# Expert attention on eight cores: gate steps in the step table, a new order of steps, value sums moved to GpSimd, selectors built in the last round

## The chip, the cores and the metric

The kernel runs as one program on the 8 cores of one Trainium2 chip. Two cores share one of four batches; all eight do the same work up to the last stages. The metric is the device time of the slowest core in microseconds (us), and the median of several executions is compared.

## What is computed

Two transformer-like blocks run one after the other on 1024 tokens of width 128. Block 0 is a state-space scan, then an attention whose values and outputs come from experts. Block 1 is a plain causal attention, then an attention with a mixture of experts. The change touches block 0's expert attention, the stage from 475 to about 805 us of the profiled execution:

```python
gates = sigmoid(x @ w_gate)            # 8 heads x 8 experts
sel = argmax(gates, axis=-1)
gm = one_hot(sel, EXPERTS) * gates
values = einsum('bhne,ehdk,bnd->bhnk', gm, value_experts, x)
sim = where(causal, (q * SCALE) @ k.T, -inf)
attn = softmax(sim)
out = attn @ values
out = einsum('bhne,ehkd,bhnk->bhnd', gm, output_experts, out).sum(heads)
```

## The kernel before, in words

**Rounds.** The eight heads are done in four rounds of two (h = 0, 1). A round r has 16 slots u = 2j + h, one for each key block j of 128 keys and each head. `scores(u)` (lines 1485 to 1489, TensorE) writes the scores of block j against all later queries into PSUM banks 2 and 3 (h = 0) or 4 and 5 (h = 1); ScalarE takes the exponential into `Pq` (line 1663, called `e{u}`); GpSimd adds it into `acc` (lines 1739 and 1743, `a{u}`; in the last round VectorE adds those of h = 1, lines 1844 and 1847). `e{u}` waits for `a{u-4}`, as both use one buffer. `weighted(j)` (line 1518, `p{j}`) multiplies exponentials and values. `tail` (line 1530) sums `acc` of the round before, in slot 1.

**Steps.** The softmax needs row maxima ahead of the scores, so while round p runs, the steps of round p + 1 are done between its scores, in an order written by hand in `SLOTS` (three parts for each slot; a trailing "-" means the step belongs to round p itself). A step "qk" projects queries and keys of a head: three matmuls of 512 columns for each half (lines 643 to 645), two copies of each half by ScalarE (lines 1625 and 1626), two subtractions by VectorE (lines 1792 and 1795, the last one of a half is `ql{h}{f}`). A step "x" is one block of scores (line 1464) whose row maximum VectorE takes (line 1808). A step "V" is the value product of one token block c and head h for all eight experts (lines 643 to 645), which VectorE multiplies with the gates (line 1818), and whose eight experts are then added: for odd c by GpSimd in three instructions (`by_pool`, lines 1714 to 1718), for even c by one VectorE reduction (line 1782). "twice" and "dup" are copies by ScalarE (lines 1634 and 1637). "M" (line 1773), "last" (line 1426) and `R` (line 1776) turn the maxima into rows of `QB`; `scores(0)` and `scores(1)` of the round wait for them. Each step takes the PSUM bank that was used longest ago (`bank_turns`): 6 and 7, from slot 8 on also 2 and 4. The products of h = 1 in the opening lie in `vtmp1`, which shares memory with the exponentials, so `e0` of round 0 waits for their sums.

**The opening.** Ahead of round 0 its own steps are done in the order `OPENING` with all eight banks. Among them is "turn": 16 transposing products of the one-hot matrix `g_x` and of `g_m` (lines 1897 and 1900, each two instructions) into banks 6 and 7, and four copies by ScalarE (line 1909). Before it VectorE computes the gates in eight chained instructions (`gates_dve`, lines 1922 to 1936). GpSimd first fills constants (`ones`), rounds weights (`rest_of_weights`, lines 1596 and 1598), and then builds `wide`, the selectors of the output stage, in four multiplications of 64x1024 (line 1698), and `gwide` (line 1702).

**After the rounds** the output stage (lines 1560 to 1573, 1866) uses `wide` and `gwide`; then come the plain attention, whose tables stay, and the last stages.

Of the kernel before, what the change touches and what calls it, by code (L numbers as in the profile page):

```python
# [37 lines left out]
HD = 64  # L38
KR = HD + NT
NE = 8  # L40
# [67 lines left out]
def adaln_kernel(nc, A, out, parts_dram):  # L108
# [5 lines left out]
    with ctx:  # L114
# [259 lines left out]
        gt_pool = steps("gt_pool", ["ones", "wide0", "wide1", "wide2", "wide3", "best"])  # L374
        gt_dve = steps("gt_dve", ["add", "gate", "max", "eq", "prio", "max2", "hot", "gm"])
# [855 lines left out]

        def is_item(what):

            return isinstance(what, tuple) or what[0] == "V"
# [5 lines left out]
        def bank_turns(moe):  # L1240

            turns, holder, age = {}, {}, dict.fromkeys(range(8), -1)

            def take(key, p, banks):
# [5 lines left out]
                holder[at] = evicted(*key[0:2], key[3]), p, key[2]  # L1250
                age[at] = len(turns)
# [15 lines left out]
            return turns  # L1267

        ROUNDS = {True: 4, False: 8}
        TURNS = {moe: bank_turns(moe) for moe in (True, False)}  # L1270
# [52 lines left out]
        def plan_dve(todo, moe):  # L1323

            steps, sums = [], []
            for what, h, r in todo:
                if what in ("dup", "twice", "V", "turn"):
                    continue
                steps += [(what, h, r)] + sums
                if what == CLOSES[moe][h, r]:  # L1330
                    steps.append(("M", h, r))
                sums = [("sum" + what, h, r)] if what[0] == "V" and not by_pool(what) else []
            return steps + sums

        class Attention:

            def __init__(self, tag, moe):
                self.moe, self.n = moe, 4 if moe else 8
                self.dma = [sem(f"{tag}_dma{par}") for par in range(2)]
                def pe_names(todo):  # L1340
                    return sum([[(f"qk{h}0", r), (f"qk{h}1", r)] if what == "qk" else [(f"last{h}" if what == "last" else item_name(h, what), r)]
                                for what, h, r in todo if what not in ("dup", "twice", "turn")], [])

                def dve_names(todo):
                    kinds = {"qk": [f"{w}{{h}}{f}" for f in range(2) for w in ("kl", "ql")], "last": ["R{h}"], "M": ["M{h}"]}
                    return sum([[(n.format(h=h), r) for n in kinds[what]] if what in kinds else [(item_name(h, what), r)]
                                for what, h, r in plan_dve(todo, moe)], [])
# [5 lines left out]
                def pool_names(todo):  # L1353
                    return [(f"{w}{item_name(h, what)}", r) for what, h, r in todo if by_pool(what) for w in "bca"]
# [49 lines left out]
        def att_pe(pe, moe):  # L1404
# [7 lines left out]
            def maxima(todo):  # L1412

                for what, h, r in todo:
# [12 lines left out]
                    elif what not in ("dup", "twice"):  # L1427
                        maxima_item(what, h, r, r % 2)
# [41 lines left out]
            def scores(u, r, par):  # L1470

                j, h = u // 2, u % 2
                if u < 2:
# [18 lines left out]
            def bank_handed_on(at):  # L1492

                held = [(what, h, f) for (what, h, r, f), (b, _, _) in TURNS[moe].items() if b == at and opening(what, h, r)]
                if held:
                    name = evicted(*held[-1])
                    pe.wait_ge(*(S.m_act if name in ("V0", "V1") else S.m_dve).upto(name, 0))

            def opening(what, h, r):

                return (what, h, r) in FIRST[moe]

            def weighted(j, r, par):

                pe.wait_ge(*S.s_act.upto(f"e{2 * j + 1}", r))
                if j == 0:
                    pe.wait_ge(*S.t_act.upto("ln", r - 1))
                    if r == 0:
                        bank_handed_on(0)
                        bank_handed_on(1)  # L1510
                if moe:
                    for h in range(2):
                        pe.wait_ge(*(S.v_pool.upto(f"aV{j}{h}", r) if j % 2 else S.m_dve.upto(f"sumV{j}{h}", r)))
# [99 lines left out]
        def att_act(act, moe):  # L1613
# [36 lines left out]
            def body(r, p, par, behind):  # L1650

                for u in range(2 * NT):
# [5 lines left out]
                    else:  # L1658
                        act.wait_ge(*S.added(12 + u, r - 1))
                        if moe and r == 0:  # L1660
                            for step, _, _ in [step for step in FIRST[moe] if step[0][0] == "V" and step[1] == 1][-2:]:
                                act.wait_ge(*(S.v_pool.upto(f"a{step}1") if by_pool(step) else S.m_dve.upto(f"sum{step}1")))
# [21 lines left out]
        def att_pool(pool, moe):  # L1684

            S = mo if moe else at
            if moe:
# [3 lines left out]
                for r in range(2):  # L1691
                    rest_of_weights(pool, S, r)
                pool.wait_ge(*S.w_pool.upto("lo", 1))
                rows, best = slice(0, NE * 8), slice(NE * 8, NE * 8 + 8)
                for r in range(S.n):
                    shape = [NE * 8, NE, 2, HD]
                    row = ident[rows, 2 * NE * r:2 * NE * r + 2 * NE].rearrange("r (h e) -> r e h", h=2).unsqueeze(3)
                    pool.tensor_tensor(wide[:, r].rearrange("r e (h k) -> r e h k", h=2), row.to_broadcast(shape),
                                       one_col[rows].unsqueeze(2).unsqueeze(3).to_broadcast(shape), ALU.mult
# [927 lines left out]
```

## Time and profile before

| what | value |
|---|---|
| median of 3 executions | 1368.68 us (1368.22 to 1369.15) |
| the profiled execution's own time | 1368.31 us |
| its span, slowest core (core 4) | 1366.8 us |
| the other cores | 1361.7 to 1366.4 us, clock 0.925 to 0.930 |
| TensorE, VectorE, ScalarE, GpSimd busy | 85%, 66%, 48%, 44% of the span |
| first exponential of rounds 0, 1, 2, 3 | 532.2, 581.1, 630.5, 678.8 us |
| last output copy of round 3 | 705.7 us |

Times in rows count from the start of the span. A row's first number is the start, the second the length (of a run of like instructions, from the first start to the last end). A bracket holds the idle time of that engine before the instruction and what ended it. PE is TensorE, PEld its weight loads, DVE VectorE, ACT ScalarE, POOL GpSimd. Half of the granted clock (0.50) is 1.2 GHz, 1.00 is 2.4 GHz.

### The profile page before, as it was taken

To read this page: it belongs to the slowest core of one execution; us is meant where nothing else is said; L and a number is where in the kernel's file an instruction comes from. 1 tells how busy PE (TensorE), PEld (TensorE's weight loads), DVE (VectorE), ACT (ScalarE), POOL (GpSimd) and SP (SyncE) were. 2 spreads that over 40 slices of the span, in tenths; PEclk is the share of its full clock that TensorE was granted. 3 is DMA by queue.
4 is the path that set the end of the run, shared out by engine and by line. 5 is a ranking of instruction groups with operands and counts; after the bars stand their busy time and mean duration, and the time that the engine had idled before them with its cause. 6 is when DMAs were issued, how large, how long until landed. Compare 5 with 4: busy or idle time off the path is not lost.

```text
span 1366.8 us, 20986 instructions; the slowest of 8 cores (1361.7 to 1366.8 us)
## 1 busy us (share of the span) xinstructions
PE 1165.7 (85%) x6008; PEld 664.2 (49%) x6008; DVE 906.1 (66%) x1346; ACT 662.8 (48%) x889; POOL 597.8 (44%) x493
## 2 busy tenths in 40 slices
PE   5769999989998647989989977999999996798767
PEld 2546767666666434555543334555555542122123
DVE  3878888888785368878864446667677634677222
ACT  3446666665655332355330024666666633276623
POOL 7746565655553234866830002666666660000000
PEclk9779999999999768999999998999999998599969
DMA  5000000000000100000000000000000020000000
GB/s 170 14 1 3 3 3 3 3 3 4 3 3 2 39 1 1 21 27 25 1 1 16 28 15 6 7 7 7 7 7 1 1 76 0 1 1 1 1 0 8
DMA packets 8747, 17.80 MB, mean 13 GB/s; under 512 B 3200, under 2 KB 5120, under 8 KB 8096
## 3 DMA queue, kind: packets, MB, share of 16 engines
q1 hardware_dynamic: 8640, 16.47, 3.9%
q8 instruction: 55, 0.90, 0.3%
q14 instruction: 52, 0.43, 0.1%
HBM read 15.81 MB, written 0.66 MB: 12 GB/s over the span
## 4 chain that ended last, share of the span: by engine, by line
PE 56%; DVE 17%; ACT 14%; issue 11%; POOL 1%; DVEq 1%; ACTq 0%; POOLq 0%
PE PS L1518 6%; PE PS L1573 5%; PE PS L1464 4%; PE PS L1485 4%; PE PS L1486 3%; DVE arena L1808 2%; PE PS L2046 2%; PE PS L2068 2%; PE PS L643 2%; PE PS L2032 2%; PE PS L1530 2%; DVE arena L2181 2%; PE PS L722 2%; PE PS L645 2%; PE PS L644 2%
## 5 line engine op out<-in xcount | busy, mean ns | idle before, releaser
L1743 POOL TENSOR_TENSOR arena<-arena 128x896 f32<-128x896 f32 (+6 forms) x154 | 201.1, 1321 | 60.9 <-ACT arena L1663 60.2
L1663 ACT ACTIVATE arena<-PS 128x1024 f32<-128x1024 f32 (+3 forms) x192 | 124.5, 650 | 196.6 <-PE PS L1489 97.3
L1808 DVE TENSOR_REDUCE arena<-PS 128x1 f32<-128x512 f32 (+3 forms) x288 | 150.6, 552 | 71.9 <-PE PS L1467 40.7
L1485 PE MATMUL PS<-QA,KA 128*128 128x512 f32 (+3 forms) x288 | 118.7, 413 | 2.7 <-DVE QB L1776 2.5
L1518 PE MATMUL PS<-arena 128*64 128x512 f32 (+3 forms) x576 | 114.0, 502 | 0.5 <-issue 0.3
L1464 PE MATMUL PS<-KA,QA 128*128 128x512 f32 (+3 forms) x288 | 101.8, 403 | 9.9 <-ACT QA L1634 7.1
L1739 POOL TENSOR_TENSOR arena<-arena,one_col 128x1024 f32<-128x1024 f32 x22 | 41.3, 1893 | 151.2 <-ACT arena L1663 88.3
L2181 DVE TENSOR_REDUCE arena<-PS 128x1 f32<-128x512 f32 x128 | 82.5, 686 | 27.5 <-PE PS L2046 26.7
L1486 PE MATMUL PS<-QB,KB 72*128 72x512 f32 (+3 forms) x288 | 100.7, 351 | 0.0
L1464 PEld LDWEIGHTS PS<-KA,QA 128*128 128x128 f32 x288 | 54.4, 198 | 56.9 <-issue 52.8
L1074 DVE TENSOR_TENSOR arena<-PS,arena 128x512 f32<-128x512 f32 x64 | 44.1, 689 | 55.1 <-PE PS L722 42.4
L1995 POOL TENSOR_TENSOR arena<-arena 128x512 f32<-128x512 f32 x4 | 5.1, 1274 | 172.2 <-ACT arena L2117 172.2
L2136 ACT ACTIVATE arena<-PS 128x1024 f32<-128x1024 f32 x64 | 64.4, 1023 | 26.8 <-PE PS L2057 26.6
L722 PE MATMUL PS<-arena 128*128 128x256 f32 x256 | 70.8, 399 | 7.2 <-ACT arena L907 4.2
L1866 DVE TENSOR_TENSOR arena<-arena,PS 128x1024 f32<-128x1024 f32 x36 | 43.6, 1220 | 46.6 <-PE PS L1562 38.7
L897 ACT ACTIVATE arena<-PS 128x512 f32<-128x512 f32 x64 | 38.1, 595 | 71.6 <-PE PS L710 58.0
L1485 PEld LDWEIGHTS PS<-QA,KA 128*128 128x128 f32 x288 | 57.5, 200 | 25.1 <-issue 23.1
L1573 PE MATMUL PS<-arena 128*128 128x512 f32 x128 | 66.1, 642 | 4.2 <-DVE arena L1866 4.2
L2046 PE MATMUL PS<-arena,scan_w 64*128 64x512 bf16 x128 | 47.9, 433 | 17.4 <-DVE arena L2181 17.2
L1086 DVE SCALAR_TENSOR_TENSOR arena<-arena,PS 64x64 f32<-64x64 f32 x192 | 53.8, 280 | 11.9 <-DVE arena L1086 0.5
L555 POOL TENSOR_TENSOR arena<-arena 128x1024 f32<-128x1024 f32 x16 | 38.0, 2373 | 52.7 <-DVE arena L1053 52.7
L1486 PEld LDWEIGHTS PS<-QB,KB 72*128 72x128 f32 x288 | 55.8, 194 | 2.3
(347 smaller groups left out, 2828.2 us busy)
## 6 DMA issues: line engine op xcount, KB each, us to landing
scan_w<-in_proj SPq DMA_DIRECT2D x3, 1024.0 KB, 13.7
arena<-in_moe_v SPq DMA_DIRECT2D x4, 512.0 KB, 4.7
arena<-in_moe_out SPq DMA_DIRECT2D x4, 512.0 KB, 4.6
scan_w<-in_ffn_experts SPq DMA_DIRECT2D x1, 2048.0 KB, 11.2
scan_w<-in_scan_out SPq DMA_DIRECT2D x1, 1024.0 KB, 18.7
arena<-in_att_qk SPq DMA_DIRECT2D x8, 128.0 KB, 2.1
arena<-in_mod SPq DMA_DIRECT2D x1, 768.0 KB, 7.5
xT<-in_x SPq DMA_DIRECT2D x1, 512.0 KB, 4.3
```

The costliest lines, as they stand in the source:

```text
L722: last = mm(bank(5)[:, 2 * P * k:2 * P * k + 2 * P], Bro[par][:, P * c:P * c + P], Cblk[:, c].rearrange("n h t -> n (h t)"), start=True, s ...
L1464: last = mm(B[:, 0:k1 - k0], QA[:, par, h, P * i:P * i + P], KA[:, par, h, k0:k1], start=True, stop=not diag, skip_group_check=True)
L1485: mm(o, KA[:, par, h, P * j:P * j + P], QA[:, par, h, q0:q1], start=True, stop=False, skip_group_check=True)
L1486: last = mm(o, KB[0:KR, par, h, P * j:P * j + P], QB[0:KR, par, h, q0:q1], start=False, stop=not diag, skip_group_check=True)
L1518: last = mm(bank(i)[64 * h:64 * h + 64, q0 - HALF * i:q1 - HALF * i], V1[:, par, j, h, :], Pq[:, j % 2, h, q0:q1], start=(j == 0), stop=(j ...
L1573: last = mm(bank(i), wo_e[:, r % 2, e, :], v2(masked[:, e % 2, :])[i], start=(n == 2), stop=(n == NOUT), skip_group_check=True)
L1663: act.activation(Pq[:, j % 2, h, P * j:T], bank(2 + 2 * h, 2)[:, P * j:T], ACT.Exp).then_inc(*S.s_act.step(f"e{u}"))
L1743: pool.tensor_tensor(acc[:, h, P * j:T], acc[:, h, P * j:T], Pq[:, j % 2, h, P * j:T], ALU.add).then_inc(*S.s_pool.step(f"a{u}", r))
L1808: dve.tensor_reduce(dst, B[:, 0:n], AX.X, ALU.max).then_inc(*S.m_dve.step(name, r))
L2046: mm(bank(6 + h), Qs[g][a][row, P * i:P * i + P], v2(Ks[g][a])[f][row], start=True, stop=True, tile_position=(64 * h, 0)).then_inc(*fm_pe. ...
L2136: act.activation(P4[:, k % 2, 2 * a:2 * a + 2].rearrange("p a t -> p (a t)"), bank(2 + 2 * a, 2), ACT.Exp).then_inc(*fa_act.step(f"e{u}"))
L2181: dve.tensor_reduce(mhalf[:, 2 * a + h, f, i:i + 1], bank(6 + h), AX.X, ALU.max).then_inc(*fm_dve.step(f"x{a}{n}{h}"))
```

## The change

- The eight gate instructions become steps "g00" to "g70" of `OPENING`, issued by `att_dve`. They stay first, in the same order.
- `OPENING` has a new order: one head's "qk" and two of its value steps, the turn, then the rest; V00 is no longer in it, V21 is.
- `by_pool` now gives every value sum of the opening to GpSimd: by the old rule V21, V01 and V41 of it would be VectorE's (V01, V00 and V41 were).
- `SLOTS` has a new order for all four rounds. V00 becomes a step of the round itself (slot 1), V21 one of the round before (slot 15).
- `bank_turns` also notes who used each bank last in each round; `scores(0)` and `scores(1)` of every round, not only of round 0, wait until that user has been read out. By the tables that is V71 for bank 2 and x141 for bank 4 in each round of the expert attention, and x151 and x141 in the plain one.
- GpSimd builds `gwide` ahead of the weights, and `wide` in the last round, a quarter after the work of each of slots 1, 3, 5 and 7 (`hot_rows`). The output stage waits for the last of them.

```diff
-        def by_pool(item):
+        def by_pool(item, h, r):
-            return item[0] == "V" and item[1:2] in ("1", "3", "5", "7")
+            return item[0] == "V" and (item[1:2] in ("1", "3", "5", "7") or (len(item) > 1 and (item, h, r) in FIRST[True]))
...
         SLOTS = {
             True: (
-                " |  | qk1 qk0 twice0",
-                " | V10 V00 x010 twice1 | x020 V60-",
-                " | x000 V21- | ",
-                " | V20- x030 | x040 V30-",
-                " | V40- | x041",
-                " |  | x060 V50",
-                "dup0 |  | x050",
-                "x061 | x051 V61- x070 | V70",
-                " | x100 x071 x110 x130 | V11 V01 x120",
-                " | x140 | ",
-                " | V31 | V41 x151",
-                " |  | x150 V51 last0 x161",
-                " |  | x171",
-                " |  | x160 x170",
-                " |  | dup1 x141",
-                " | V71 | last1",
+                " | qk0 | qk1 twice0",
+                " | V00- twice1 | x010 V10 x020",
+                " |  | V60- x000",
+                " | V20- x040 | x030 V30- dup0",
+                " |  | V40- V50",
+                " |  | x041 x060",
+                " |  | ",
+                "x050 x061 | x051 V61- V70 | x120",
+                "x100 | x070 x110 | x071 V11 V01",
+                "x130 | x140 | ",
+                "x150 | V31 V41 | x151",
+                " |  | x170",
+                "x160 |  | x161",
+                "V51 |  | x171",
+                " |  | ",
+                "last0 |  | x141 V21 last1 dup1 V71",
...
         OPENING = {
             True: (
-                "V01 qk1 qk0 dup1 V00 V11 turn0 x100 x110 x000 x030 x010 V10 x150 x041 x120 "
-                "x020 V31 twice1 x151 x040 dup0 x141 V50 x051 x130 V51 x070 x050 x060 x161 x171 "
-                "x160 x071 x061 x170 x140 last0 twice0 last1 V70 V71 V41 "
+                "g00 g10 g20 g30 g40 g50 g60 g70 qk1 V21 twice1 dup1 V01 turn0 x141 x100 x110 V11 qk0 "
+                "twice0 V10 x000 x150 x030 x020 dup0 V31 x010 x120 x041 x051 x171 x151 x130 x040 x140 V50 "
+                "x061 x071 x060 x160 V51 x070 x050 x170 x161 last0 last1 V70 V71 V41 "
...
+                left[at, p] = holder[at][0], key[2]
...
-                    if r == 0:
-                        for at in (2 + 2 * h, 3 + 2 * h):
-                            bank_handed_on(at)
+                    for at in (2 + 2 * h, 3 + 2 * h):
+                        bank_handed_on(at, r - 1)
...
+            def bank_handed_on(at, p):
+
+                if (at, p) in LEFT[moe]:
+                    name, r = LEFT[moe][at, p]
+                    pe.wait_ge(*(S.m_act if name in ("V0", "V1") else S.m_dve).upto(name, r))
...
-                pe.wait_ge(*gt_pool.upto("best"))
+                pe.wait_ge(*gt_pool.upto("wide3"))
...
+            def hot_rows(r):
+
+                rows, shape = slice(0, NE * 8), [NE * 8, NE, 2, HD]
+                row = ident[rows, 2 * NE * r:2 * NE * r + 2 * NE].rearrange("r (h e) -> r e h", h=2).unsqueeze(3)
+                pool.tensor_tensor(wide[:, r].rearrange("r e (h k) -> r e h k", h=2), row.to_broadcast(shape),
+                                   one_col[rows].unsqueeze(2).unsqueeze(3).to_broadcast(shape), ALU.mult
+                                   ).then_inc(*gt_pool.step(f"wide{r}"))
...
                     maxima(steps_in(moe, p, u))
+                    if moe and r == S.n - 1 and u in (1, 3, 5, 7):
+                        hot_rows(u // 2)
...
+                    if is_gate_step(what):
+                        gate_step(dve, int(what[1]))
+                    elif what == "qk":
...
-            gates_dve(dve)
             att_dve(dve, True)
```

## Rows read from the trace of the kernel before

**Rows 1.** Windows: stretch, length, busy (count) of PE, PEld, DVE, ACT, POOL, then clock, DMA.

```profile
475.00:497.30 22.30, 6.42 (x21) 4.88 (x22) 20.56 (x20) 6.04 (x10) 14.51 (x8) 0.65 0.00 0
...
507.30:532.20 24.90, 19.28 (x73) 13.27 (x74) 19.85 (x36) 2.00 (x2) 8.98 (x18) 0.74 0.00 0
...
581.10:630.50 49.40, 45.24 (x222) 26.61 (x223) 40.78 (x61) 23.09 (x33) 37.23 (x43) 1.00 0.09 35
...
678.80:706.80 28.00, 26.34 (x133) 13.65 (x133) 20.03 (x20) 13.14 (x19) 13.88 (x12) 1.00 0.00 1
```

**Rows 2.** The timeline of VectorE, the gates and the first row maximum.

```profile
471.39 1.29 DVE L1611 TENSOR_TENSOR h_lo<-hT,h_hi 128x512 fp32r<-128x512 f32 x2 [1.64 <-ACT h_hi L1605]
...
480.86 1.15 DVE L1928 TENSOR_TENSOR arena<-arena 128x512 f32<-128x512 f32 x1
482.11 2.20 DVE L1930 TENSOR_TENSOR arena<-arena,prio 128x512 f32<-128x512 f32 x1
...
485.20 1.40 DVE L1934 TENSOR_TENSOR arena<-arena 128x512 f32<-128x512 f32 x1
486.71 2.19 DVE L1936 TENSOR_TENSOR arena<-arena 128x512 f32<-128x512 f32 x1
...
507.99 0.29 DVE L1808 TENSOR_REDUCE arena<-PS 128x1 f32<-128x128 f32 x1 [9.09 <-PE PS L1467]
```

**Rows 3.** The timeline of GpSimd: the first two of the four selectors.

```profile
479.57 1.89 POOL L1698 TENSOR_TENSOR arena<-ident,one_col 64x1024 bf16<-64x1024 f32 x1
481.42 2.33 POOL L1698 TENSOR_TENSOR arena<-ident,one_col 64x1024 bf16<-64x1024 f32 x1
```

**Rows 4.** The timeline of TensorE: the turn and the first step after it.

```profile
497.32 3.65 PE L1897 MATMUL PS<-ident,arena 128*64 128x128 f32 x16 [14.43 <-DVE arena L1818]
500.90 3.05 PE L1900 MATMUL PS<-ident,arena 128*8 128x128 f32 x16
507.31 0.45 PE L1464 MATMUL PS<-KA,QA 128*128 128x128 f32 x1 [3.35 <-ACT QA L1634]
```

**Rows 5.** The timeline of ScalarE: the copies of the turn, and `e0` of round 0.

```profile
504.05 2.17 ACT L1909 ACTIVATE arena<-PS 64x512 bf16<-64x512 f32 x4 [18.72 <-PE PS L1900]
...
532.22 1.02 ACT L1663 ACTIVATE arena<-PS 128x1024 f32<-128x1024 f32 x1 [22.89 <-POOL arena L1718]
```

**Rows 6.** The timeline of GpSimd: where the sums of V70 and V71 begin.

```profile
528.51 0.74 POOL L1714 TENSOR_TENSOR arena<-arena 128x256 f32<-128x256 f32 x1 [7.21 <-DVE arena L1818]
...
530.27 0.73 POOL L1714 TENSOR_TENSOR arena<-arena 128x256 f32<-128x256 f32 x1
```

**Rows 7.** The timeline of VectorE: the end of the opening.

```profile
525.30 2.35 DVE L1776 TENSOR_TENSOR QB<-PS,neg_delta 8x1024 fp32r<-8x1024 f32 x2
527.68 0.69 DVE L1818 TENSOR_TENSOR arena<-PS,arena 128x512 f32<-128x512 f32 x1
...
530.97 1.07 DVE L1782 TENSOR_REDUCE arena<-arena 128x64 f32<-128x512 f32 x1
```

**Rows 8.** The timeline of TensorE: the start of round 1.

```profile
579.62 0.50 PE L1485 MATMUL PS<-QA,KA 128*128 128x512 f32 x1
...
581.37 0.47 PE L643 MATMUL PS<-h_hi,wqk_hi 128*128 128x512 f32 x1 [0.42 <-POOL wv_lo L1598]
...
584.64 0.47 PE L643 MATMUL PS<-h_hi,wqk_hi 128*128 128x512 f32 x1 [1.65 <-DVE QB L1795]
...
589.72 0.47 PE L643 MATMUL PS<-wv_hi,h_hi 128*128 128x512 f32 x1 [0.85 <-DVE QB L1795]
...
590.89 1.94 PE L1530 MATMUL PS<-arena,ones_f 128*64 128x512 f32 x8
```

**Rows 9.** The timelines of GpSimd (two rows) and ScalarE in the last round.

```profile
690.57 0.73 POOL L1714 TENSOR_TENSOR arena<-arena 128x256 f32<-128x256 f32 x1 [3.44 <-DVE arena L1818]
...
693.29 1.83 POOL L1743 TENSOR_TENSOR arena<-arena 128x768 f32<-128x768 f32 x1
...
702.64 0.75 ACT L1663 ACTIVATE arena<-PS 128x256 f32<-128x256 f32 x2 [0.84 <-POOL arena L1743]
```

More of the change, by code:

```diff
@@ L373, in adaln_kernel @@
         gt_act = steps("gt_act", ["exp", "hot", "best"])
-        gt_pool = steps("gt_pool", ["ones", "wide0", "wide1", "wide2", "wide3", "best"])
-        gt_dve = steps("gt_dve", ["add", "gate", "max", "eq", "prio", "max2", "hot", "gm"])
+        gt_pool = steps("gt_pool", ["ones", "best", "wide0", "wide1", "wide2", "wide3"])
+        GATE_STEPS = ["add", "gate", "max", "eq", "prio", "max2", "hot", "gm"]
+        gt_dve = steps("gt_dve", GATE_STEPS)
         f_in = sem("f_in")
@@ L1328, in plan_dve @@
                     continue
+                if is_gate_step(what):
+                    steps.append((what, h, r))
+                    continue
                 steps += [(what, h, r)] + sums
@@ L1331, in plan_dve @@
                     steps.append(("M", h, r))
-                sums = [("sum" + what, h, r)] if what[0] == "V" and not by_pool(what) else []
+                sums = [("sum" + what, h, r)] if what[0] == "V" and not by_pool(what, h, r) else []
             return steps + sums
@@ L1341, in pe_names @@
                     return sum([[(f"qk{h}0", r), (f"qk{h}1", r)] if what == "qk" else [(f"last{h}" if what == "last" else item_name(h, what), r)]
-                                for what, h, r in todo if what not in ("dup", "twice", "turn")], [])
+                                for what, h, r in todo if what not in ("dup", "twice", "turn") and not is_gate_step(what)], [])
                 def dve_names(todo):
@@ L1346, in dve_names @@
                     return sum([[(n.format(h=h), r) for n in kinds[what]] if what in kinds else [(item_name(h, what), r)]
-                                for what, h, r in plan_dve(todo, moe)], [])
+                                for what, h, r in plan_dve(todo, moe) if not is_gate_step(what)], [])
                 def act_names(todo):
@@ L1426, in maxima @@
                         pe.transpose(bank_of(moe, what, h, r)[0:NT, 0:P], mcol[:, h], ident).then_inc(*S.m_pe.step(f"last{h}", r))
-                    elif what not in ("dup", "twice"):
+                    elif what not in ("dup", "twice") and not is_gate_step(what):
                         maxima_item(what, h, r, r % 2)
@@ L1690, in att_pool @@
                 pool.wait_ge(*gt_pool.upto("ones"))
[L1691 to L1699, printed above, removed]
-                                       ).then_inc(*gt_pool.step(f"wide{r}"))
-                pool.wait_ge(*gt_pool.upto("wide3"))
+                best = slice(NE * 8, NE * 8 + 8)
                 pool.tensor_tensor(gwide.rearrange("r q (h k) -> r (q h) k", h=2),
@@ new lines, in gate_step @@
+            name = GATE_STEPS[at]
+            if name == "add":
+                dve.wait_ge(*gt_act.upto("exp"))
+                last = dve.tensor_scalar(g_e, g_e, 1.0, None, ALU.add)
+            else:
+                dve.wait_ge(*gt_dve.upto(GATE_STEPS[at - 1]))
+            if name == "gate":
+                last = dve.reciprocal(gates, g_e)
+            elif name == "max":
+                last = dve.tensor_reduce(g_m, gates, AX.X, ALU.max)
+            elif name == "eq":
+                last = dve.tensor_tensor(g_x, gates, g_m.unsqueeze(2).to_broadcast(U), ALU.is_equal)
+            elif name == "prio":
+                last = dve.tensor_tensor(g_x, g_x, prio.unsqueeze(1).to_broadcast(U), ALU.mult)
+            elif name == "max2":
+                last = dve.tensor_reduce(g_p, g_x, AX.X, ALU.max)
+            elif name == "hot":
+                last = dve.tensor_tensor(g_x, g_x, g_p.unsqueeze(2).to_broadcast(U), ALU.is_equal)
+            elif name == "gm":
+                last = dve.tensor_tensor(gm, g_x, gates, ALU.mult)
```

52 lines of the change are left out of this document (17 added, 35 removed).

## The prediction, made before the change was run

> **What bounds the kernel now.** I read the page first, then the windows of the expert attention, then the timelines of its engines at three places: the opening, the start of a round, and the last round. The windows tell what sets the pace [rows 1]. In a full round TensorE works 45.2 of 49.4 us at the full clock. In the two stretches of the opening it works only 6.4 of 22.3 and 19.3 of 24.9 us, and VectorE 20.6 and 19.9. So the opening is a chain that runs through VectorE, and a round is TensorE's.
>
> The chain of the opening has two bad places. The turn begins at 497.3, after 14.4 us without work on TensorE, because it waits for VectorE to read V00 out of bank 7, and that read stands behind the gates and eight subtractions of both heads [rows 4]. Then ScalarE needs 2.2 us for the turn's copies, "twice" stands behind them, and TensorE is idle for another 3.4 us [rows 4, 5]. VectorE waits 9.1 us for its first row maximum [rows 2]. The maxima end at 527.65 and `e0` starts at 532.2 [rows 5, 7].
>
> **Part 1, the gates.** Multiplications of 512 elements of VectorE take 0.65 us when GpSimd is quiet (two in 1.29), but 1.15, 2.20, 1.40 and 2.19 among the gates [rows 2]. They lie beside the four selectors, whose first takes 1.89 us and the other three 2.33 [rows 3]. Each of the slow ones ends some 0.5 us after a selector does. So one waits until the other is through, and the waiting one then delays the next by 0.44. With the selectors gone the four take 0.69 each. The three ahead of the turn save 4.75 - 2.07 = 2.7, so the one-hot matrix is there at 486.6 - 2.7 = 483.9, and the gates end at 484.7. The Trainium skill, "SBUF — State Buffer", section "Who interferes with whom", says that a VectorE instruction with two SBUF inputs and a GpSimd instruction that reads SBUF block one another for a whole instruction. The trace agrees (2.19 against 0.65 us). By that rule the 2.7 us are won here and contention returns where the selectors go; by a row alone one would count only 1.89 us for each there.
>
> **Part 2, the new opening.** Banks 6 and 7 are unused when the turn comes, so it starts at 484.1 and, at 6.6 us as before [rows 4], ends at 490.7. "twice1" is done by then, and x141 follows at once: 16 us earlier than the first maximum before. VectorE goes on from 484.8: four subtractions at 0.72, as V's [rows 7], (487.7), V21 (488.4). V01 uses the same half of `vtmp1` and must wait for GpSimd's sum of V21, 1.76 and 0.15 to start [rows 6]: it ends at 491.1. Three maxima and V11 follow (493.0), then a wait for ScalarE, which copies the turn until 493.0 and head 0's first half until 493.7 (0.6 for 512 columns, an estimate from `e0`'s 1.02 for 1024 [rows 5]): the next four subtractions end at 496.6, V10 at 497.2, x000 starts at 497.4. What is left for VectorE comes from rows. After 507.3 it was busy 19.85 us [rows 1]. Less three V multiplications of 0.69 and a sum of 1.07 [rows 7] that is 16.7 to the last `R`; less x100, x110, x141 and V10, 1.6 in all and now done before, 15.1. I add 1.2 us for waits on TensorE at half clock, as before (an estimate from the clock of 0.74 in rows 1). The last `R` ends at 513.7 in place of 527.65: 13.9 us earlier. Bounds: 12.5 (half clock longer) and 15 (no waits).
>
> **Part 3, the early sums.** V41's sum goes from VectorE, beside V71's, to GpSimd, behind it. GpSimd starts such sums every 1.76 us [rows 6], so `e0` comes 6.3 us after the last `R` in place of 4.6, at 520.0: of the 13.9 us 12.2 remain. TensorE idles longer ahead of round 0 and its clock stays at half longer, for 0.7 us (estimate, 0 to 1.5). Gain so far 11.5 us. The other sums taken from VectorE (1.07 each) lie in a place where it waits anyway, and count nothing. `gwide` goes ahead of the weights, where GpSimd is idle until ScalarE has rounded them: nothing.
>
> **Part 4, the ends of rounds.** The new slot 15 holds x141, V21, last1 and V71, and V71 lies in bank 2, which `scores(0)` of the next round writes: it now waits until VectorE has read it. Count from TensorE's start of x141. TensorE needs 2.4 us for these steps and `weighted(7)`, and would go on. VectorE does x141 and M (to 1.0), waits for V21's product (to 1.45), multiplies it (2.1), does `R` at 1.2 (3.35), the sum of V21 at 1.07 and then V71 at 0.69 [rows 7]: 5.2. So TensorE stands 2.8 us at each of three round starts. Queued behind are all of `scores(0)`, the projections and `e0`; ScalarE and GpSimd wait too.
>
> Something comes back in slots 0 and 1. Before, TensorE waited 0.42 for rounded weights, 1.65 for the bank of the second head's projection and 0.85 for V00's bank, and only then came the tail, 11.3 us after the scores began [rows 8]. Now the weights are ready (GpSimd's rounding is later by some 1.3 us behind V51, the scores by 2.8), and the tail stands between V00 and x010, where it covers the wait for the last subtraction. Worked through with the same lengths, the same steps (four projections, two scores, V10, V00, x010, tail) are over 11.75 us after the start of the scores in place of 13.2: 1.45 us better, in rounds 1 and 2 only, as round 3 has no projections. Sum over the rounds: 3 x 2.8 - 2 x 1.45 = 5.5 us lost. Bounds: 0 (VectorE ahead, other waits absorbed) and 9 (more waits inside, between banks 6 and 7). The longer order inside a round has the same steps; as TensorE is without a gap there, I count 0.
>
> **Part 5, the last round.** V00 is now multiplied and summed behind VectorE's copy of `acc`, and `weighted(0)` waits: 0.9 us. Then GpSimd. It is not full there (13.9 of 28 us [rows 1]), but `e8`, `e10` and `e12` need its adds of `a4`, `a6`, `a8`. V30's sum comes late, at 690.57, and takes until 693.29, 2.7 us where 1.76 is usual [rows 6, 9], as VectorE multiplies beside it; `a4` follows, and already now `e12` waits 0.84 us for GpSimd [rows 9]. Behind V30 come now selector, `a4`, selector, `a6`, selector, `a8`: 691.3 (0.7 later) + 2.7 + 3 x 1.89 + 1.83 + 1.55 + 1.25 = 704.3 (each add is 128 columns and so some 0.3 shorter than the one before), and with four adds of VectorE between them, 0.44 each, 706.1. `e12` was at 702.64: 3.5 us later, the 0.9 in it. The end of the round hangs on it. Bounds 1.5 and 4.5. A wait on `wide3` at the output costs nothing, it is done 10 us ahead.
>
> **Sum.** -12.2 + 0.7 + 5.5 + 3.5 = -2.5 us. The profiled execution took 1368.31 (span 1366.8), 0.4 less than the median 1368.68. The forecast for the median is 1366.2 us, 0.18% less. Changes within 0.2% (2.7 us) can't be told from none here. The plain attention gains waits on x151 and x141, which VectorE has read slots earlier: nothing.
>
> **Rivals.**
> - The round ends don't stall. For it: VectorE has about 8 us to spare in a round [rows 1] and may find V71 read before TensorE comes. Against it: the order of its five instructions is fixed. Loss 0 in place of 5.5: 1360.7.
> - GpSimd's last round has room after all, with only the 0.9 us lost: 1363.6. Against it: the wait of `e12` that is already there [rows 9].
> - It ends slower: inside the rounds. Steps of slots 7 to 10 follow each other in banks 6 and 7 and TensorE waits for VectorE there. The price is three full rounds at this loss; from 1.75 us a round on the result is slower by over 0.2%, and at 2.5 it is 1373.7. For it: VectorE works 40.8 of 49.4 us [rows 1] and needs about as long for a maximum of 512 columns as for a V (0.69), more than TensorE for its product. Against it: TensorE has no gap there now with the same steps.
> - The opening gives less: the chain is bound by GpSimd's sums and half clock, gain 7 in place of 11.5: 1370.7.
>
> **Chances.** Forecast 0.45 (its own range 1363.5 to 1369.5, a third of it below 1365.9), no stall 0.2, room on GpSimd 0.1, slow rounds 0.17, small opening 0.08. Faster by over 0.2%: 0.15 + 0.2 + 0.1 = 0.45. Slower: 0.15 from the slow rounds and 0.02 from the opening. The same: 0.38. The range must hold the no-stall case and most of the slow rounds: 1360 to 1372.5.
>
> **What would show it.** VectorE's gate multiplications at 0.7 us; the turn at about 484; `e0` of round 0 at 520; TensorE idle nearly 3 us ahead of `scores(0)` of rounds 1 to 3, with VectorE's V71 as what ended it; `e12` of the last round waiting 3 us for GpSimd. I would be wrong on the opening if the turn still waited for a bank, and on the sum if rounds run shorter than 49.

## The result: slower by 0.36%

The changed kernel took 1375.13 us (median of 7 executions, 1371.13 to 1417.36) against 1368.68 us. Executions in which some cores ran at a lower clock are left out of the ratio, which is 1.0036 with a 95% interval of 1.0025 to 1.0047, so 4.9 us slower (3.4 to 6.4). The forecast was 1366.2 us, 0.18% faster: wrong in its sign. The profiled execution took 1371.97 us, its span was 1370.2 us on core 2 (1364.3 to 1370.1 on the others), the mean clock 0.920 to 0.929 where it was 0.925 to 0.930 before.

To see where the time went I read marks of ScalarE's timeline on one core of each kernel: from the exponential of the gates to `e0` of round 0 (the opening), from there to the output copy of round 0 and on from copy to copy (rounds), and from the last one to the first output copy of the plain attention (output stage and what follows). The last column is the ratio to the kernel before, with its interval. The experiments are told below.

| kernel (core) | opening | round 0 | 1 | 2 | 3 | output | ratio |
|---|---|---|---|---|---|---|---|
| before (7) | 57.4 | 47.6 | 49.0 | 48.5 | 28.3 | 170.6 | 1 |
| changed (7) | 44.8 | 47.8 | 52.2 | 52.9 | 36.3 | 172.8 | 1.0036 (1.0025 to 1.0047) |
| old slots (7) | 44.8 | 47.4 | 48.8 | 49.9 | 32.2 | 171.4 | 0.9946 (0.9933 to 0.9958) |
| selectors in the opening (7) | 49.2 | 48.9 | 53.4 | 51.4 | 32.4 | 171.8 | 1.0040 (1.0021 to 1.0060) |
| V21 in slot 14 (7) | 44.8 | 51.1 | 56.3 | 53.6 | 34.8 | 171.3 | 1.0090 (1.0077 to 1.0104) |
| selectors at round starts (4) | 44.8 | 47.8 | 52.2 | 53.0 | 33.4 | 170.5 | 1.0008 (0.9997 to 1.0019) |
| old slots, selectors at round starts (7) | 45.3 | 47.5 | 48.9 | 50.0 | 28.7 | 170.1 | 0.9912 (0.9880 to 0.9943) |
| before, selectors in the last round (7) | 53.5 | 46.8 | 50.2 | 48.6 | 31.7 | 173.4 | 1.0043 (1.0020 to 1.0065) |
| last0 and V21 earlier (7) | 44.8 | 51.5 | 54.7 | 52.9 | 32.4 | 171.7 | 1.0068 (1.0043 to 1.0094) |
| unread products (5) | 45.7 | 47.8 | 51.4 | 51.1 | 34.3 | 171.8 | 1.0012 (0.9987 to 1.0037) |
| unread products, selectors at round starts (0) | 45.2 | 48.0 | 51.3 | 51.2 | 30.9 | 170.4 | 0.9959 (0.9933 to 0.9985) |
| V21's sum on GpSimd (0) | 45.6 | 50.2 | 50.5 | 50.1 | 33.1 | 171.7 | 1.0006 (0.9987 to 1.0024) |

From the first row to the second the opening is 12.6 us shorter, the rounds are 15.8 longer and the stage after them 2.2: 5.4 in all, which agrees with the 4.9 measured.

One core stands for eight here, and where the clock falls at another moment on other cores, their rounds differ by 1 to 4 us. Three such differences matter below. Round 2 of the kernel before is 49.8 and 49.9 us on cores 0 and 2, against 48.5 on the other six. The last column of the changed kernel is 172.7 or 172.8 on cores 0, 5 and 7 and 171.1 to 171.5 on the other five. The cores of the last run in the table differ most: 47.8 to 50.2, 50.5 to 54.3 and 50.1 to 53.0 us in rounds 0 to 2.

**The opening** did nearly what was predicted. VectorE's gates and V01, timeline of the changed kernel, core 2, against [rows 2]:

```profile
477.42 0.69 DVE L1938 TENSOR_TENSOR arena<-arena 128x512 f32<-128x512 f32 x1
478.22 0.69 DVE L1940 TENSOR_TENSOR arena<-arena,prio 128x512 f32<-128x512 f32 x1
...
479.80 0.69 DVE L1944 TENSOR_TENSOR arena<-arena 128x512 f32<-128x512 f32 x1
480.60 0.69 DVE L1946 TENSOR_TENSOR arena<-arena 128x512 f32<-128x512 f32 x1
...
486.80 0.69 DVE L1825 TENSOR_TENSOR arena<-PS,arena 128x512 f32<-128x512 f32 x1 [2.03 <-POOL arena L1721]
```

TensorE's turn and its wait at the start of round 0, behind the first scores, same core, against [rows 4]:

```profile
480.64 3.24 PE L1904 MATMUL PS<-ident,arena 128*64 128x128 f32 x16 [2.99 <-DVE arena L1944]
483.81 1.91 PE L1907 MATMUL PS<-ident,arena 128*8 128x128 f32 x16
485.65 0.33 PE L1473 MATMUL PS<-KA,QA 128*128 128x128 f32 x1
...
517.69 0.77 PE L644 MATMUL PS<-h_hi,wqk_hi 128*128 128x512 f32 x1 [4.67 <-DVE QB L1802]
```

And `e0`, which still waits for GpSimd's sums, same core, against [rows 5]:

```profile
514.39 1.02 ACT L1666 ACTIVATE arena<-PS 128x1024 f32<-128x1024 f32 x1 [21.70 <-POOL arena L1721]
```

This core came to the gates 3.4 us earlier than the core of the rows before, so in its predecessor's time the turn starts at 484.1, as forecast, and `e0` at 517.8 where 520.0 was forecast. This core has the shortest opening of the eight (43.1 us); with core 7's 44.8 `e0` would be at 519.6. The turn takes 5.1 us, not 6.6: the granted clock is 0.74 over it, and was 0.55 before.

**A round start.** TensorE, changed kernel, core 7, end of round 1 (only the waits and the first products behind them), against [rows 8]:

```profile
614.61 0.27 PE L1435 MATMUL PS<-ident,arena 128*8 128x128 f32 x1 [0.65 <-DVE arena L1780]
...
618.22 0.47 PE L1493 MATMUL PS<-QA,KA 128*128 128x512 f32 x1 [2.19 <-DVE arena L1825]
...
619.73 0.63 PE L644 MATMUL PS<-h_hi,wqk_hi 128*128 128x512 f32 x1
...
623.66 0.47 PE L644 MATMUL PS<-h_hi,wqk_hi 128*128 128x512 f32 x1 [1.19 <-DVE QB L1802]
623.97 0.39 PE L645 MATMUL PS<-h_lo,wqk_hi 128*128 128x512 f32 x1
```

VectorE at that time, same core: M, V21, `R`, V21's sum, V71.

```profile
614.11 0.35 DVE L1780 TENSOR_TENSOR arena<-arena 128x4 f32<-128x4 f32 x1
614.38 0.68 DVE L1825 TENSOR_TENSOR arena<-PS,arena 128x512 f32<-128x512 f32 x1
615.09 1.22 DVE L1783 TENSOR_TENSOR QB<-PS,neg_delta 8x1024 fp32r<-8x1024 f32 x1
616.34 1.03 DVE L1789 TENSOR_REDUCE arena<-arena 128x64 f32<-128x512 f32 x1
617.29 0.68 DVE L1825 TENSOR_TENSOR arena<-PS,arena 128x512 f32<-128x512 f32 x1
```

The two waits are 0.65 and 2.19, together 2.84 us; 2.8 were forecast. At the other two round starts of this core they are 0.65 and 1.98, and 0.64 and 2.18. V71's read ends at 617.97 and `scores(0)` starts at 618.22. New is what follows: a product in the middle of a series then lasts 0.63 us (619.73), where it takes 0.39 at full clock (623.97). The windows of the same core show why (length, busy time and count of PE, PEld, DVE, ACT, POOL, then the granted clock), two at this round start, then one in the output stage:

```profile
618.50:621.50 3.00, 3.00 (x10) 2.15 (x9) 0.00 (x0) 1.12 (x2) 1.11 (x3) 0.57 0.01 3
...
624.50:627.50 3.00, 2.50 (x9) 1.63 (x9) 2.37 (x4) 2.37 (x4) 0.00 (x0) 0.71 0.01 3
...
706.50:712.50 6.00, 6.00 (x11) 1.96 (x12) 0.00 (x0) 2.08 (x2) 0.00 (x0) 0.50 0.00 0
```

The clock fell to half (1.2 GHz) behind the waits, at all three round starts of all eight cores, and again at the end of round 3. In the kernel before, the whole round of [rows 1] has 1.00, and the same part of the output stage ran almost at full clock (windows of core 4):

```profile
706.00:712.00 6.00, 4.38 (x14) 1.35 (x14) 0.66 (x1) 2.85 (x3) 0.00 (x0) 0.96 0.00 0
712.00:718.00 6.00, 3.84 (x6) 1.30 (x6) 4.08 (x4) 0.00 (x0) 0.00 (x0) 0.50 0.00 0
```

But the kernel before was not free of this. On its cores 0 and 2 the clock fell at the start of round 2, and these are the cores on which that round is 1.3 us longer. TensorE's wait and the window behind it, kernel before, core 0:

```profile
628.70 0.47 PE L643 MATMUL PS<-h_hi,wqk_hi 128*128 128x512 f32 x1 [1.72 <-DVE QB L1795]
...
630.00:633.00 3.00, 2.87 (x9) 1.99 (x10) 2.33 (x4) 2.48 (x5) 0.00 (x0) 0.63 0.00 0
```

Core 4 has waits of the same length there (0.41, 1.72 and 0.50 us) and kept its clock.

**The last round.** GpSimd of the changed kernel, core 7, is occupied without a gap from 690 to 702, against [rows 9]; the selectors are L1707:

```profile
690.07 1.89 POOL L1707 TENSOR_TENSOR arena<-ident,one_col 64x1024 bf16<-64x1024 f32 x1
691.92 2.52 POOL L1748 TENSOR_TENSOR arena<-arena 128x768 f32<-128x768 f32 x1
694.41 2.47 POOL L1707 TENSOR_TENSOR arena<-ident,one_col 64x1024 bf16<-64x1024 f32 x1
696.84 2.04 POOL L1748 TENSOR_TENSOR arena<-arena 128x640 f32<-128x640 f32 x1
698.85 1.89 POOL L1707 TENSOR_TENSOR arena<-ident,one_col 64x1024 bf16<-64x1024 f32 x1
```

ScalarE, same core, waits for it ahead of `e10`, `e12` and `e14`:

```profile
698.97 0.87 ACT L1666 ACTIVATE arena<-PS 128x384 f32<-128x384 f32 x2 [2.78 <-POOL arena L1748]
702.36 0.66 ACT L1666 ACTIVATE arena<-PS 128x256 f32<-128x256 f32 x2 [2.51 <-POOL arena L1748]
703.58 0.58 ACT L1666 ACTIVATE arena<-PS 128x128 f32<-128x128 f32 x2 [0.56 <-POOL arena L1748]
```

### The profile page after: what moved, and what is told of

Same layout as the page of the kernel before. It is cut to its first block, busy times and chain, and to the rows that moved or that the text cites. A ratio compares the mean times of both kernels' runs of the same rounds, so it can differ in the third digit from the quotient of the medians.

```text
span 1370.2 us, 20977 instructions; the slowest of 8 cores (1364.3 to 1370.2 us)
## 1 busy us (share of the span) xinstructions
PE 1169.4 (85%) x5969; PEld 664.4 (48%) x6008; DVE 897.9 (66%) x1343; ACT 663.6 (48%) x889; POOL 600.6 (44%) x502
## 4 chain that ended last, share of the span: by engine, by line
PE 56%; DVE 17%; ACT 14%; issue 11%; POOL 1%; DVEq 0%; ACTq 0%; POOLq 0%
PE PS L1521 6%; PE PS L1576 5%; PE PS L1473 4%; PE PS L1493 4%; PE PS L1494 3%; DVE arena L1815 2%; PE PS L2057 2%; PE PS L1533 2%; PE PS L2079 2%; PE PS L644 2%; PE PS L723 2%; DVE arena L2192 2%; PE PS L2043 2%; PE PS L646 1%; ACT L898 1%
## 5 line engine op out<-in xcount | busy, mean ns | idle before, releaser
L1493 PE MATMUL PS<-QA,KA 128*128 128x512 f32 (+3 forms) x288 | 120.4, 419 | 11.5 <-DVE arena L1825 6.3
L1873 DVE TENSOR_TENSOR arena<-arena,PS 128x1024 f32<-128x1024 f32 x36 | 43.6, 1221 | 45.7 <-PE PS L1565 37.6
L2057 PE MATMUL PS<-arena,scan_w 64*128 64x512 bf16 x128 | 47.4, 428 | 17.8 <-DVE arena L2192 17.6
L1799 DVE TENSOR_TENSOR KA<-PS,KA 64x512 fp32r<-64x512 f32 x48 | 33.4, 695 | 40.4 <-ACT KA L1628 39.4
```

The lines of the kernel that those rows point to most:

```text
L1493: mm(o, KA[:, par, h, P * j:P * j + P], QA[:, par, h, q0:q1], start=True, stop=False, skip_group_check=True)
L2057: mm(bank(6 + h), Qs[g][a][row, P * i:P * i + P], v2(Ks[g][a])[f][row], start=True, stop=True, tile_position=(64 * h, 0)).then_inc(*fm_pe. ...
```

## The experiments

The theory after the result: the new slots cost the forecast waits and, behind them, half clock, which the forecast left out; the selectors cost more than forecast as well. Rivals were that the rounds lose inside, between banks 6 and 7, or that the opening gave less. The trace speaks against the first: from 580.7 to 613.9 us, the rest of round 1, TensorE of the changed kernel, core 7, shows no wait.

**Old slots.** The changed kernel with all lines of `SLOTS` as before; V00 stands in the opening in V21's place.

```diff
-                " | qk0 | qk1 twice0",
-                " | V00- twice1 | x010 V10 x020",
...
-                "last0 |  | x141 V21 last1 dup1 V71",
+                " |  | qk1 qk0 twice0",
+                " | V10 V00 x010 twice1 | x020 V60-",
...
+                " | V71 | last1",
...
-                "g00 g10 g20 g30 g40 g50 g60 g70 qk1 V21 twice1 dup1 V01 turn0 x141 x100 x110 V11 qk0 "
+                "g00 g10 g20 g30 g40 g50 g60 g70 qk1 V00 twice1 dup1 V01 turn0 x141 x100 x110 V11 qk0 "
```

> The changed kernel with the old order of steps inside the rounds (and V00 in place of V21 in the new opening, as the old order needs it); early GpSimd sums and selectors in the last round stay. Theory A (the new round order costs: TensorE stands before scores(0) of rounds 1 to 3 for V71's bank, and its clock falls afterwards): the opening keeps its 13 us, rounds 1 and 2 go back from 52 and 53 to 49 us each, round 3 from 36.3 to about 32 (the selectors stay there): about 1360 us. Theory B (the long rounds come from something else, the earlier start or the GpSimd sums): rounds stay at 52 to 53 us and the time at 1371 to 1373.

Measured: 1359.71 us, ratio 0.9946. The opening keeps its gain; rounds 1 to 3 are 3.4, 3.0 and 4.1 us shorter than in the changed kernel, round 0 0.4, the output stage 1.4. The new order of slots therefore costs 12.3 us, about all that the opening gives. Round 2's 49.9 us hold a fall of the clock at its start, as on cores 0 and 2 of the kernel before.

**Selectors in the opening.** The changed kernel with the four selectors behind the rounded weights again.

```diff
                     rest_of_weights(pool, S, r)
+                pool.wait_ge(*S.w_pool.upto("lo", 1))
+                for r in range(S.n):
+                    hot_rows(r)
...
-                    if moe and r == S.n - 1 and u in (1, 3, 5, 7):
-                        hot_rows(u // 2)
```

> The changed kernel with the four selector multiplications back in the opening, behind the weights. Theory A (in the last round they delay GpSimd's adds, and the exponentials wait): round 3 goes from 36.3 to about 32 us, the output stage loses its extra 1.7 us, and the opening gives back 2.7 us by the contention with the gates: in sum 3 us faster than the changed kernel, 1369. Theory B (round 3 is long by the stall at its start alone): round 3 stays near 36 and the kernel is 2.7 us slower, 1375.

Measured: ratio 1.0040, the same as the changed kernel. VectorE's gates, timeline of core 7:

```profile
475.91 1.15 DVE L1940 TENSOR_TENSOR arena<-arena 128x512 f32<-128x512 f32 x1
477.17 2.19 DVE L1942 TENSOR_TENSOR arena<-arena,prio 128x512 f32<-128x512 f32 x1
```

They are as slow as before [rows 2] and the opening is 4.4 us longer, where 2.7 were expected; rounds 0 to 2 are 0.8 us longer together, round 3 is 3.9 and the output 1.0 us shorter. The move wins in one place what it loses in the other, and the gain of 3 us that I expected did not come.

**V21 in slot 14.** To shorten VectorE's queue of slot 15, V21 goes one slot earlier.

```diff
-                " |  | ",
-                "last0 |  | x141 V21 last1 dup1 V71",
+                " | V21 | ",
+                "last0 |  | x141 last1 dup1 V71",
```

> The changed kernel with V21 moved from slot 15 to slot 14, so that VectorE reads V71 out of bank 2 some 1.7 us earlier relative to TensorE. Theory A (the stall before scores(0) and the clock after it): the stall falls from 2.0 plus 0.65 to under 1 us, the half clock after it goes away, each of three round starts wins 2 to 3 us: 1364. Theory B (the stall is small change and covered): 1371 or more.

Measured: 1379.31 us, ratio 1.0090, slower still. TensorE, core 7, end of round 1:

```profile
621.51 0.27 PE L1435 MATMUL PS<-ident,arena 128*8 128x128 f32 x1 [2.95 <-DVE arena L1780]
...
624.08 0.77 PE L1493 MATMUL PS<-QA,KA 128*128 128x512 f32 x1 [0.75 <-DVE arena L1825]
```

The wait for V71 fell from 2.19 to 0.75 us, but the one for M rose from 0.65 to 2.95. VectorE shows the reason:

```profile
617.47 0.69 DVE L1825 TENSOR_TENSOR arena<-PS,arena 128x512 f32<-128x512 f32 x1 [0.43 <-PE PS L1435]
618.27 1.04 DVE L1789 TENSOR_REDUCE arena<-arena 128x64 f32<-128x512 f32 x1
619.34 1.22 DVE L1783 TENSOR_TENSOR QB<-PS,neg_delta 8x1024 fp32r<-8x1024 f32 x1
620.59 0.29 DVE L1815 TENSOR_REDUCE arena<-PS 128x1 f32<-128x128 f32 x1
```

V21's product and its sum now stand, with head 0's `R`, ahead of x141, on which M and last1 hang. My remedy missed: the same work was only queued elsewhere.

**Selectors at the round starts.** Two each at the start of rounds 1 and 2, ahead of `add(0)`, where GpSimd waits for work.

```diff
+                    if moe and u == 0 and r in (1, 2):
+                        for k in range(2):
+                            hot_rows(2 * r - 2 + k)
...
-                    if moe and r == S.n - 1 and u in (1, 3, 5, 7):
-                        hot_rows(u // 2)
```

> The changed kernel with the selectors built by GpSimd at the starts of rounds 1 and 2, two each, where it is idle for 10 us until the tail. Theory A (selectors in the last round cost about 4 us there and the half clock into the output stage): round 3 about 32 us, output stage 1.7 shorter, 1366. Theory B: no change from the changed kernel, 1371 to 1373.

Measured: ratio 1.0008. Rounds 1 and 2 are the same to 0.1 us, round 3 is 2.9 us shorter and the output stage 2.3. The selectors cost nothing at a round start.

**Old slots and selectors at the round starts**: both edits above in one kernel.

> New opening and early GpSimd sums, the old order inside the rounds, and the selectors at the idle starts of rounds 1 and 2. Theory A (the selectors cost 3.8 us in the last round and nothing in GpSimd's 9 idle us at a round's start): round 3 goes from 32.1 to 28.3 us, the others stay at 47.5, 48.8, 50: 4 us less than with the selectors in the last round, 0.991 of the kernel before. Theory B (VectorE and GpSimd contention moves with them): rounds 1 and 2 grow by what round 3 wins.

Measured: 1358.6 us, ratio 0.9912 (0.9880 to 0.9943), the fastest kernel here, about 12 us below the kernel before. Against the old slots alone round 3 is 3.5 us shorter and the output stage 1.3.

**The kernel before with the selectors in the last round.** Only their place changes, and that of `gwide`, which goes ahead of the weights.

```diff
-                pool.wait_ge(*S.w_pool.upto("lo", 1))
...
-                pool.wait_ge(*gt_pool.upto("wide3"))
...
+                    if moe and r == S.n - 1 and u in (1, 3, 5, 7):
+                        hot_rows(u // 2)
```

> The kernel before, with one part of the change alone: the selectors in the last round. Theory A: the gates' multiplications go to 0.7 us and the chain through VectorE that releases the turn ends 4.2 us earlier; round 3 goes from 28.3 to 32.1 us; sum about 0, within 0.1%. Theory B (the gates were not on the chain): 4 us slower.

Measured: ratio 1.0043. The opening is 3.9 us shorter, with all gates at 0.69 or 0.70; round 3 is 3.4 us longer and the output 2.8. By the stages of core 7 the loss is 2.8 us; the timed 5.9 us (2.7 to 8.9) is more, and the rest stays open. A result within 0.1% of the kernel before was expected, so this was a miss too. The output stage follows the last round's wait at half clock (windows of core 7, while [rows 1] has 1.00 to 706.8):

```profile
705.80:708.80 3.00, 1.85 (x6) 0.71 (x8) 0.00 (x0) 1.00 (x1) 0.00 (x0) 0.50 0.00 0
```

**last0 and V21 earlier.** A second try at the queue: last0 from slot 15 to 12, V21 to 14.

```diff
-                "x160 |  | x161",
+                "x160 |  | x161 last0",
                 "V51 |  | x171",
-                " |  | ",
-                "last0 |  | x141 V21 last1 dup1 V71",
+                " | V21 | ",
+                " |  | x141 last1 dup1 V71",
```

> The changed kernel with V21 in slot 14 and last0 in slot 12, so that VectorE has only x141, M, the second R and V71 in the last slot. Theory A (TensorE waits at the round ends for VectorE's queue of packed steps, and moving V21 alone left the first R and V21's sum ahead of x141): the waits fall from 2.6 us (3.7 with V21 alone) to about 1, the clock stays full, rounds 1 and 2 at about 50, round 3 at 33.5: 1365, 0.998 of before. Theory B (GpSimd, which must finish V51 and the weights, holds the round end): rounds stay at 52 or longer.

Measured: ratio 1.0068, slower again. At the end of round 1 M's own operation takes 1.94 us instead of 0.35, beside GpSimd's rounding of 128x1024, and TensorE waits 3.24 us for it (timelines of VectorE, GpSimd and TensorE, core 7):

```profile
617.50 1.94 DVE L1780 TENSOR_TENSOR arena<-arena 128x4 f32<-128x4 f32 x1
...
617.09 2.33 POOL L1601 TENSOR_TENSOR wv_lo<-arena,wv_hi 128x1024 fp32r<-128x1024 f32 x1
...
619.59 0.27 PE L1435 MATMUL PS<-ident,arena 128*8 128x128 f32 x1 [3.24 <-DVE arena L1780]
```

Behind it the next scores wait 1.14 us for ScalarE's output copy, not for V71: the bank's wait is gone, and other waits stand in its place.

**Unread products.** The clock's part alone: TensorE multiplies 8 times 512 columns that nobody reads ahead of `scores(0)` of rounds 1 to 3, and 8 times ahead of head 1's projection in rounds 1 and 2, where it waits anyway.

```diff
+                            if moe and h == 1 and f == 0 and r > 1:
+                                filler(5, 1 - r % 2)
...
+            def filler(at, par):
+
+                for _ in range(8):
+                    mm(bank(at), KA[:, par, 0, 0:P], QA[:, par, 0, 0:HALF], start=True, stop=True, skip_group_check=True)
...
+                    if moe and h == 0 and r > 0:
+                        filler(3, 1 - par)
```

> The changed kernel with eight products of 512 columns that nobody reads ahead of scores(0) of rounds 1 to 3, and eight ahead of the second head's projection in rounds 0 to 2 (results unchanged). They lie in TensorE's waits. Theory A (half of the loss is the clock, which falls after these waits): the waits stay, matmuls of 0.63 us after them go back to 0.39, rounds 1, 2 and 3 are 1 to 2.5 us shorter each: 1367. Theory B (the half clock costs nothing, as the stretch waits for VectorE anyway): no gain, or 1 us slower.

Measured: ratio 1.0012 (0.9987 to 1.0037). TensorE of core 5 at the end of round 1 still waits a little behind each set, so the added work lies inside the old waits:

```profile
613.62 2.11 PE L1484 MATMUL PS<-QA,KA 128*128 128x512 f32 x8
615.95 0.47 PE L1502 MATMUL PS<-QA,KA 128*128 128x512 f32 x1 [0.23 <-DVE arena L1834]
...
618.48 2.01 PE L1484 MATMUL PS<-QA,KA 128*128 128x512 f32 x8
620.99 0.47 PE L644 MATMUL PS<-h_hi,wqk_hi 128*128 128x512 f32 x1 [0.50 <-DVE QB L1811]
```

And the windows of that core, in place of 0.57 and 0.71 above:

```profile
616.60:619.60 3.00, 3.00 (x15) 2.47 (x14) 0.17 (x1) 1.87 (x3) 0.77 (x2) 1.00 0.01 3
619.60:622.60 3.00, 1.99 (x8) 1.06 (x7) 2.59 (x4) 2.11 (x4) 0.00 (x0) 1.00 0.01 3
```

All eight cores have 1.00 behind all three round starts. Rounds 1 to 3 are 0.8, 1.8 and 2.0 us shorter than in the changed kernel although TensorE does more: 4.6 us were the clock alone.

**Unread products and selectors at the round starts**: both in one kernel.

> The changed kernel with both remedies at once: the unread products ahead of scores(0) of rounds 1 to 3 and ahead of head 1's projection, and the selectors built two each at the starts of rounds 1 and 2. Theory: the round-start waits and the clock that they cost are one item, the selectors in the last round another, so both gains add up. Rounds 0 to 2 should last as with the products alone (47.8, 51.4, 51.1 us; a selector at a round start costs nothing), round 3 some 31 instead of 34.3 (3.3 less), and the output stage 170.2 instead of 171.8. By the changed kernel's 1.0036 less 4.7 + 0.9 us of clock and less 3.3 + 0.7 us of selectors beyond that: about 1364, ratio 0.996 to 0.998. Rival: what the selectors cost was itself half clock in the output stage alone, so that with the products little more is won; then round 3 stays at 34 us.

Measured: 1361.86 us, ratio 0.9959 (0.9933 to 0.9985). Round 3 falls from 34.3 to 30.9 and the output from 171.8 to 170.4, as the theory said; the two costs add up. Against the kernel with the selectors at the round starts alone (1.0008, 0.9997 to 1.0019) this is where the timed runs show the clock's price too: the intervals do not overlap. This run also holds what the new slots cost at full clock: against before, the rounds are 0.4, 2.3, 2.7 and 2.6 us longer, 8.0 in all.

**V21's sum on GpSimd**, in every round.

```diff
-            return item[0] == "V" and (item[1:2] in ("1", "3", "5", "7") or (len(item) > 1 and (item, h, r) in FIRST[True]))
+            return item[0] == "V" and (item[1:2] in ("1", "3", "5", "7") or (item[0:2], h) == ("V2", 1) or (len(item) > 1 and (item, h, r) in FIRST[True]))
```

> The changed kernel with one thing changed: the sum of V21's eight experts, which stands in VectorE's queue between R of head 1 and V71's multiplication in slot 15, is done by GpSimd in every round. Theory: TensorE's second wait at a round start is VectorE's queue of slot 15, so it falls by that sum's 1.03 us, from 2.19 to about 1.15 us, and rounds 1 to 3 each become 1 us shorter; if the granted clock then stays at full speed, each also loses the 1 to 2 us of half clock. Total 1362 to 1370 us; with the clock still falling ratio about 1.0015, with the clock full about 0.998. Rival: something else holds bank 2 or the order ahead of scores(0) (GpSimd's sum of V51 in the same product buffer as V71, or ScalarE), so the wait stays near 2.2 us and the time at 1.0036.

Measured: ratio 1.0006. TensorE at the starts of rounds 1 and 2, core 7:

```profile
567.07 0.77 PE L1493 MATMUL PS<-QA,KA 128*128 128x512 f32 x1 [1.04 <-DVE arena L1825]
...
618.88 0.47 PE L1493 MATMUL PS<-QA,KA 128*128 128x512 f32 x1 [1.25 <-ACT arena L1675]
```

The wait fell to 1.04 and 1.25 us, by the sum's length, as the queue theory wants. At the second start ScalarE's output copy is what ends it. The clock still fell on some cores at some round starts (0.50 at 627 to 630 on core 7), on others not; core 0, the one of the table, kept 1.00 at all three.

## Why the prediction was wrong

**Right.** The gates and the start of the turn came where parts 1 and 2 had them, and `e0` within half a microsecond on core 7: the opening gives 12.6 us there (11.5 forecast). The Trainium skill, "SBUF — State Buffer", section "Who interferes with whom", has a VectorE instruction with two SBUF inputs and a GpSimd instruction that reads SBUF block one another for a whole instruction. The traces agree: the gates' multiplications take 0.69 us without the selectors and up to 2.19 with them put back. Of the 12.6 us the two runs that move the selectors show 3.9 to 4.4 as theirs; no run splits the rest between the new order and the early sums. The plain attention did not change (seven rounds in 236.4 us on core 7, 236.5 before). The wait of part 4 was right as well: V71's bank, 2.84 us where 2.8 were forecast, shown by the row of V71 and by the run that took 1.03 us out of VectorE's queue.

**The step that failed** is part 4's sum over the rounds, "3 x 2.8 - 2 x 1.45 = 5.5 us lost". It needed a term for the clock and had none, though parts 2 and 3 priced half clock in the opening: it took the durations behind the waits at full clock ("Worked through with the same lengths"). The round of [rows 1] has 1.00, but its waits are 0.42, 1.65, 0.50 and 0.85 us, spread over 8 us; and cores 0 and 2 of the same trace, which the forecast did not use, show what such a fall costs, 1.3 us of round 2. With the unread products the clock stays at 1.00 and 4.6 us of the rounds go. The other error in that sum is what comes back in slots 0 and 1. In the run with unread products the ten steps are over 12.2 us after the start of the scores (615.95 to 628.14) against 11.75 forecast and 13.2 before, so 1.0 in place of 1.45; in the changed kernel, partly at half clock, they take 14.1 us (core 7, 618.22 to 632.35), and nothing comes back. By experiment the new slots cost 12.3 us against the old ones. Against the kernel before it is 8.0 us at full clock and 4.6 of clock, nearly the same, where 5.5 and V00's 0.9 were in the sum. Against before, round 3 of the run with both remedies leaves no more than 2.6 us for the start's wait and V00 together, so V00's 0.9 is not seen by itself.

**Part 5** had the right mechanism, and its size in the round was near: the selectors cost 3.4 to 3.5 us of round 3 (selectors moved away in the new kernel with unread products, and in the one with old slots), where 2.6 were forecast beside V00. What it missed lies behind the round, and the windows point to the clock again: with the selectors in the last round TensorE enters the output stage at half speed, and without them at 1.00 with the old slots and with the unread products (in the new kernel alone, core 4, 703.2 to 706.2 us are at 0.54 and the next 3 us at 1.00). The last column grows by 1.3 us with the old slots, 1.4 with the unread products, 2.3 in the new kernel and 2.8 in the one before. These are sizes of the whole column, which runs on into the plain attention, where the clock falls at places that differ by kernel. Where ScalarE first rounds the next block's input (`h_hi`, line 1608 of the changed kernel), 106 to 109 us behind the last copy of round 3, the same four differences are 2.7, 2.7, 0.7 and 1.2 us. So the size at the output stage itself lies between 0.7 and 2.7, and that the clock alone makes it is argued: no run kept it up there with the selectors in place. I had written that at the output a wait on `wide3` "costs nothing", which is true of the wait: the last selector ends at 700.7, before the round does.

The ledger by experiments: opening -12.6, slots +12.3, selectors +4.8 (3.5 + 1.3 with the old slots, 3.4 + 1.4 with the unread products), sum +4.5 us; measured +4.9 (3.4 to 6.4). The forecast had -11.5, +5.5 + 0.9 and +2.6. The rival of slow rounds had a price near the one found (1373.7 us), but that was luck, as its place was wrong: the waits of TensorE and the half clock behind them lie at the round starts, not in slots 7 to 10.

What stays open: the further 0.5 and 0.9 us of rounds 1 and 2 at full clock, between 2.84 - 1.0 and the 2.3 and 2.7 found, and the timed excess of the kernel before with late selectors.

## What to carry to other kernels

Where the engine that sets the pace gets a new wait, price what it does after the wait too: look at the granted clock behind the nearest wait of that size in the trace, on every core, and count the products that follow at half speed. A packed slot is a queue; before a step is moved out of it, write down what then stands ahead of the first thing that the bounding engine wants, and rather give its work to an engine that is idle there. Background work belongs where its engine waits for the bounding one, here a round start, and not in the stage whose end hangs on that engine.

## What the runs showed of the hardware

- The clock of TensorE went to half after two waits of 0.65 and 2.19 us with 1.4 us of work between them, and the four windows of 3 us behind them had 0.57, 0.86, 0.71 and 0.73. With 8 products of 512 columns in place of the long wait it stayed at 1.00. With the wait at 1.04 to 1.25 us it fell in some rounds and cores only, and in the kernel with old slots it fell once too (0.55 at 618.5 to 621.5, selectors at the round starts, core 7). With waits of 0.41, 1.72 and 0.50 us at the start of round 2 of the kernel before, it fell on core 0 (0.63 at 630 to 633) and stayed on core 4.
- Unread work made rounds shorter: 16 more products at each of the first two of these starts and 8 at the third, and 0.8, 1.8 and 2.0 us less (the timed ratios, 1.0012 and 1.0036, have intervals that overlap; with the selectors at the round starts, 0.9959 and 1.0008, they do not).
- A VectorE operation on 128x4 took 1.94 us beside a GpSimd operation on 128x1024 of 2.33 us, 0.35 us otherwise: the short one, begun 0.4 us behind the long one, ends with it.
